# The last two weight groups of an up stage ordered by token half, and a new layout of the down stage's buffers

**Profiler page.** How to read it: one execution, slowest core, us unless ns; L and a number is a source line. 1 busy time by engine, 2 the same in 40 slices (tenths; PEclk the granted TensorE clock), 3 DMA queues, 4 the chain that set the end, 5 groups by cost and what they waited for, 6 DMA issues and landing times.

```text
span 3123.8 us, 51838 instructions; the slowest of 8 cores (3098.3 to 3123.8 us)
## 1 busy us (share of the span) xinstructions
PE 3041.6 (97%) x20144; PEld 1905.1 (61%) x20144; DVE 1804.9 (58%) x2718; ACT 800.6 (26%) x1179; POOL 167.0 (5%) x306
## 2 busy tenths in 40 slices
PE   6999999999999999999999999999989989999998
PEld 6878874444444444444444444444468878878887
DVE  2352226667665676657665676656655564745655
ACT  2221102233333333333333332333310111110201
POOL 2000000000000000000000000000010011010100
PEclk9999999999999999999999999999999999999999
DMA  9611398884555435554455535554486876878865
GB/s 148 104 47 29 64 177 248 249 210 88 98 116 118 95 85 118 115 115 90 100 116 114 100 83 116 115 115 91 115 273 192 258 242 209 289 217 249 283 216 176
DMA packets 154095, 467.00 MB, mean 149 GB/s; under 512 B 11392, under 2 KB 94464, under 8 KB 118784
## 3 DMA queue, kind: packets, MB, share of 16 engines
q0 software_dynamic: 36832, 186.83, 33.0%
q1 hardware_dynamic: 114000, 264.26, 25.7%
q10 hardware_dynamic: 3024, 12.58, 1.2%
HBM read 482.67 MB, written 109.05 MB: 189 GB/s over the span
## 4 chain that ended last, share of the span: by engine, by line
PE 91%; DMA 5%; DVE 2%; issue 1%; ACT 0%; POOL 0%; DVEq 0%; SPq 0%; ACTq 0%; POOLq 0%
PE bA L508 28%; PE dp L656 23%; PE bC L508 14%; PE bB L508 7%; PE av L445 7%; PE zp L488 6%; PE tw L522 2%; DMA ar<-hid 1%; DMA wr<-w2p 1%; PE sc L399 1%; PE av L364 1%; DMA xs<-xk 1%; PE tp L386 1%; PE pja L364 1%; DMA atd<-atr 1%
## 5 line engine op out<-in xcount | busy, mean ns | idle before, releaser
L508 PE MATMUL bA<-yr,wraw 128*128 128x512 f16 x2048 | 483.8, 379 | 0.0
L656 PE MATMUL dp<-wr,ar 128*128 128x256 bf16 x3072 | 423.3, 275 | 33.6 <-DVE as L918 27.4
L1187 ACT ACTIVATE snap<-bA 128x512 f32<-128x512 f32 x384 | 229.6, 598 | 811.1 <-PE bA L508 806.4
L508 PEld LDWEIGHTS bA<-yr,wraw 128*128 128x128 bf16 x2048 | 200.3, 98 | 241.4 <-issue 0.2
L656 PEld LDWEIGHTS dp<-wr,ar 128*128 128x128 bf16 x3072 | 302.1, 99 | 72.9 <-issue 36.1
L656 PE MATMUL dp<-wt,as 128*128 128x256 bf16 x2048 | 309.8, 275 | 0.0
L900 DVE TENSOR_TENSOR wt<-wr 128x1024 bf16<-128x1024 bf16 x128 | 88.2, 689 | 286.4 <-DMA wr<-w2p 176.0
L445 PE MATMUL av<-pt,xs 128*128 128x256 bf16 x2048 | 241.4, 273 | 6.2 <-ACT pt L1120 3.5
L508 PE MATMUL bB<-yr,wraw 128*128 128x512 f16 x1024 | 241.9, 379 | 0.0
L1265 ACT ACTIVATE pp<-dp 128x512 f32<-128x512 f32 x95 | 56.8, 598 | 682.9 <-PE dp L656 680.0
L962 DVE TENSOR_TENSOR snap<-snap,bC 128x512 f32<-128x512 f32 x128 | 87.6, 685 | 231.5 <-PE bC L508 231.4
(11 more groups left out here) (167 smaller groups left out, 4104.2 us busy)
## 6 DMA issues: line engine op xcount, KB each, us to landing
wr<-w2p SPq DMA_DIRECT2D x124, 1024.0 KB, 7.0
wraw<-w1tp POOLq DMA_DIRECT2D x32, 1024.0 KB, 8.8
wraw<-w3tp POOLq DMA_DIRECT2D x32, 1024.0 KB, 12.7
trx<-w2ch POOLq DMA_DIRECT2D x32, 1024.0 KB, 11.1
hid<-hst SPq DMA_DIRECT2D x64, 512.0 KB, 11.6
w2p<-tr SPq DMA_DIRECT2D x32, 1024.0 KB, 19.7
ar<-hid SPq DMA_DIRECT2D x48, 512.0 KB, 9.0
zb<-bo POOLq DMA_DIRECT2D x16, 1024.0 KB, 11.4
```

The costliest lines, as they stand in the source:

```text
L508: mm = t.matmul(bank[:], wk(k), yk(k), start=(first and k == 0), stop=(last and k == 7), skip_group_check=True)
L656: mm = t.matmul(bank[bk][:, col:col + 256], lhs, rhs, start=(kg == 0 and c == 0 and col == 0), stop=(kg == 7 and c == 3), skip_group_check ...
L1187: s.activation(snap[q % 2][:, idx, :], bank[:], AF.Copy).then_inc(s_snap, 1)
```

**Old kernel.**

| what | before |
|---|---|
| times of three runs | 3119.0, 3386.4, 3503.5 us (median 3386.36) |
| profiled execution: its own time | 3125.3 us |
| profiled execution: span of the slowest core | 3123.8 us |
| spans of the eight cores | 3098.3 to 3123.8 us |
| granted TensorE clock, mean of each core | 0.991 to 0.995 |
| TensorE busy with matmuls | 3041.6 us (97%) |
| VectorE, ScalarE busy | 1804.9 us (58%), 800.6 us (26%) |
| chain that ended last | TensorE 91%, DMA 5%, VectorE 2% |
| DMA | 467.00 MB, mean 149 GB/s |

**Task.**

```python
# x: (4, 4096, 2048); W1, W3: (8192, 2048); W2: (2048, 8192)
x = _layernorm(x + _L0_attn_ref(x, Ws, Wa, Wo, bo))
up_gate = jnp.einsum('bsd,hd->bsh', x, W1)
up_lin = jnp.einsum('bsd,hd->bsh', x, W3)
hidden = fwht(jax.nn.silu(up_gate) * up_lin)
x = _layernorm(x + jnp.einsum('bsh,dh->bsd', hidden, W2))
```

**Modification.** In the last four steps the order of weight group and token half is turned: (62, half 0), (63, half 0), (62, half 1), (63, half 1) instead of group 62 for both halves and then group 63. The sums of the weights of group 63 move to step 124, and `down_w(0)` to step 126. The buffers of the down stage get new places, the waits of its first loads are set anew to match, and `z` is laid out with the column block outermost. What is left out below is the indexing of `z` in the other places that use it.

```diff
-QORD = [(0, 0), (1, 0), (0, 1), (1, 1)] + [(r, tg) for r in range(2, 64) for tg in range(2)]
+QORD = [(0, 0), (1, 0), (0, 1), (1, 1)] + [(r, tg) for r in range(2, 62) for tg in range(2)] + \
+       [(62, 0), (63, 0), (62, 1), (63, 1)]
...
-        for i in range(4):
-            wr[i] = sb(SD, f"wr{i}", [128, 2, 2, 2, 4, 128], BF16)
-            if i < 3:
-                wt[i] = sb(SD, f"wt{i}", [128, 3, 2, 4, 128], BF16)
         ar, asum = [None] * 8, [None] * 8
-        for i in range(8):
-            asum[i] = sb(SD, f"as{i}", [128, 2, 3, 4, 128], BF16)
-            ar[i] = sb(SD, f"ar{i}", [128, 2, 4, 4, 128], BF16)
-        z = sb(SD, "z", [128, 2, 2, 2048], F32)
+
+        def place(names):
+            for name in names.split():
+                i = int(name[2])
+                if name[:2] == "wr":
+                    wr[i] = sb(SD, name, [128, 2, 2, 2, 4, 128], BF16)
+                elif name[:2] == "wt":
+                    wt[i] = sb(SD, name, [128, 3, 2, 4, 128], BF16)
+                elif name[:2] == "ar":
+                    ar[i] = sb(SD, name, [128, 2, 4, 4, 128], BF16)
+                else:
+                    asum[i] = sb(SD, name, [128, 2, 3, 4, 128], BF16)
+
+        place("wr0 wt0 wr1 wt1 ar0 as0 ar1 as1")
+        place("wr2 wt2 as2 as3 as4 ar4 wr3 ar5 ar6 ar2 ar3 ar7 as5")
         pp = sb(SD, "pp", [128, 2, 6, 256], F32)
+        place("as6 as7")
+        z = sb(SD, "z", [128, 4, 2, 2, 512], F32)
         p4 = sb(SD, "p4", [128, 256], F32)
...
-                                t.wait_ge(s_gate, gates_before(126))
+                                t.wait_ge(s_gate, 63)
+                                t.wait_ge(s_silu, 64)
...
-                if tg == 1 and 2 <= r + 1 < 64:
+                if tg == 1 and 2 <= r + 1 < 63:
                     w_sums(r + 1)
...
                 if q == 127:
-                    down_w(0)
+                    down_w(1)
...
                 if q == 0:
                     w_sums(1)
+                if q == 124:
+                    w_sums(63)
+                if q == 126:
+                    down_w(0)
...
-            down_w(1)
             down_a(0, 1)
...
-                c0 = db * 512
-                zz = z[:, pos, :, c0:c0 + 512]
+                zz = z[:, db, pos]
...
                 if u == 0 and b == 0:
-                    s.wait_ge(s_w2st, 32 * N_CHUNK)
+                    for i in range(2):
+                        s.wait_ge(s_hidst[i], 512)
...
                 s.wait_ge(s_o, n)
-                s.dma_start(out=d_out[j * 128:(j + 1) * 128, c0:c1],
-                            in_=z[:, k // 2, k % 2, c0:c1]).then_inc(s_out, 16)
+                s.dma_start(out=d_out[j * 128:(j + 1) * 128, 512 * c0:512 * c1].rearrange(
+                                "p (c x) -> p c x", x=512),
+                            in_=z[:, c0:c1, k // 2, k % 2, :]).then_inc(s_out, 16)
 
...
             g.wait_ge(s_p, 7 * 126)
+            w0_load(0)
+            w0_load(1)
             g.wait_ge(s_hidst[0], 16 * 31)
             a_load(0)
-            g.wait_ge(s_w2st, 32 * (N_CHUNK - 1))
-            for w, done in ((0, 1), (2, 4), (1, 6), (3, 7)):
-                g.wait_ge(s_p, 7 * 126 + done)
-                w0_load(w)
+            a_load(1)
+            g.wait_ge(s_p, 7 * 127)
+            w0_load(2)
+            g.wait_ge(s_hidst[0], 512)
+            g.wait_ge(s_p, 7 * 127 + 2)
+            a_load(2)
             g.wait_ge(s_p, 7 * 127 + 4)
-            a_load(1)
-            g.wait_ge(s_tw, 16 * (N_CHUNK - 1) + 4)
+            w0_load(3)
             a_load(3)
-            g.wait_ge(s_p, 7 * 127 + 6)
-            a_load(2)
+            g.wait_ge(s_p, 7 * 127 + 5)
+            a_load(4)
             g.wait_ge(s_p, 7 * 128)
             g.wait_ge(s_tw, 256)
-            a_load(4)
             a_load(5)
+            a_load(6)
+            a_load(7)
             g.wait_ge(s_gate, 64)
-            a_load(6)
-            for i in range(2):
-                g.wait_ge(s_hidst[i], 512)
-            a_load(7)
             for i in range(3):
                 g.wait_ge(s_y1s[i], 16 * (6 if i == 0 else 5))
             g.wait_ge(s_w2st, 32 * N_CHUNK)
```

More of the change, by code:

```diff
@@ L1013, in drain @@
                 for tt in range(2):
-                    q = v.bn_stats(bnst[:, 2 * pos + tt, db, :], z[:, pos, tt, c0:c0 + 512])
+                    q = v.bn_stats(bnst[:, 2 * pos + tt, db, :], z[:, db, pos, tt, :])
                 q.then_inc(s_dr, 2)
@@ L1019, in last_drain @@
                 u, d = 31, 9 * 31
-                zz = z[:, 1, :, 1536:2048]
+                zz = z[:, 3, 1]
                 P = pp[:, 1]
@@ L1076, in down_norm, with out_half @@
                                        ALU.mult, ALU.mult).then_inc(s_dln, 1)
-            def out_half(k, c0):
+            def out_half(k, c):
                 v.wait_ge(s_dln, 7 * 4 + 7)
-                v.tensor_scalar(z[:, k // 2, k % 2, c0:c0 + 1024], z[:, k // 2, k % 2, c0:c0 + 1024],
+                v.tensor_scalar(z[:, c:c + 2, k // 2, k % 2, :], z[:, c:c + 2, k // 2, k % 2, :],
                                 col(k, 6), col(k, 7), ALU.mult, ALU.add).then_inc(s_ov, 1)
-            down_w(1)
             down_a(0, 1)
@@ L1103, in _ @@
             out_half(3, 0)
-            out_half(3, 1024)
+            out_half(3, 2)
         @block.scalar
@@ L1281, in normalised @@
                 s.wait_ge(s_dln, 7 * c + 7)
-                s.activation(z[:, k // 2, k % 2, c0:c1], z[:, k // 2, k % 2, c0:c1], AF.Identity,
+                s.activation(z[:, c0:c1, k // 2, k % 2, :], z[:, c0:c1, k // 2, k % 2, :], AF.Identity,
                              bias=lns[:, k, 7:8], scale=lns[:, k, 6:7]).then_inc(s_o, 1)
@@ L1296, in _ @@
                 for k in range(4):
-                    normalised(T, k, 0, 2048)
+                    normalised(T, k, 0, 4)
             for u in range(24, 31):
@@ L1303, in _ @@
             read_bank(31, 1)
[L1304 to L1307, removed]
+            normalised(3, 0, 0, 4)
+            store(0, 0, 4, 13)
+            normalised(3, 1, 0, 4)
+            store(1, 0, 4, 14)
             root(4, 2, 4)
[L1309 to L1312, removed]
+            normalised(4, 2, 0, 2)
+            store(2, 0, 2, 15)
+            normalised(4, 2, 2, 4)
+            store(2, 2, 4, 16)
             s.wait_ge(s_out, 96)
@@ L1423, in out_store @@
                     g.dma_start(out=d_out[j * 128:(j + 1) * 128, c * 512:(c + 1) * 512],
-                                in_=z[:, k // 2, k % 2, c * 512:(c + 1) * 512]).then_inc(s_oc[c], 16)
+                                in_=z[:, c, k // 2, k % 2, :]).then_inc(s_oc[c], 16)
             def z_load(T, c):
@@ L1428, in z_load @@
                     n = 4 * T + k
-                    g.dma_start(out=z[:, k // 2, k % 2, c * 512:(c + 1) * 512],
+                    g.dma_start(out=z[:, c, k // 2, k % 2, :],
                                 in_=d_y1[n * 128:(n + 1) * 128, c * 512:(c + 1) * 512]
@@ L1524, in _ @@
                 sp.wait_ge(s_ov, n + 1)
-                sp.dma_start(out=d_out[j * 128:(j + 1) * 128, 1024 * n:1024 * (n + 1)],
-                             in_=z[:, 1, 1, 1024 * n:1024 * (n + 1)]).then_inc(s_out, 16)
+                sp.dma_start(out=d_out[j * 128:(j + 1) * 128, 1024 * n:1024 * (n + 1)].rearrange(
+                                 "p (c x) -> p c x", x=512),
+                             in_=z[:, 2 * n:2 * n + 2, 1, 1, :]).then_inc(s_out, 16)
     return nc
```

**Forecast.** Bound by TensorE almost everywhere, by DMA bandwidth at the seam between up and down stage. A gain of 9 us less a price of 1 us gives 8 us, from 3119.0 and 3125.3 to 3113 us, range 3098 to 3131.

**Effect.** Run time stayed within half a per cent, up by 0.2%.

| what | before | after |
|---|---|---|
| ratio after to before | | 1.002 (95% interval 1.0011 to 1.0029) |
| median of the runs compared | 3115.15 us (15) | 3122.95 us (9) |
| profiled execution: its own time | 3125.3 us | 3123.8 us |
| span of the slowest core / mean of eight | 3123.8 / 3112.3 us | 3122.2 / 3110.8 us |
| TensorE busy, slowest core | 3041.6 us | 3039.9 us |

The ratio says 0.2% slower, about 6 us (3 to 9). The medians of all 20 runs (3117.11 and 3284.95 us) also hold executions in which the cores of one die were slowed (in those with the change to a granted clock of 0.82 to 0.97), so they are not what is compared here.

A forecast was written before the change was run, and what follows sets the result against it.

The forecast's parts named there:

- TensorE's idle time at the seam between the up and the down stage, 12.9 us in all: Between up and down stage: idle of 2.5 and 8.3 us plus 2.1 us of clock cost; about 9 us come back.
- What bounds the seam: full DMA engines: From 2282.6 to 2320 us all 16 DMA engines are full, shares 1.01, 1.01 and 0.98, so DMA bandwidth is the bound.
- The fifth block lands some 5 us earlier: Down stage's fifth W2 block, landing 24.9 us after its issue before, comes some 5 us earlier, not 25; an estimate.
- four loads no longer wait for the last gate or store: At the seam, buffers freed 12 us earlier let four loads go out without that wait; listed as part of the gain.
- The prediction's own counter-case: Last weights land later, both last groups wait, bunched loads delay the fifth block just as long: about 3130 us; slower 0.03.
- The first idle of 2.5 us comes back: TensorE's idle in the first stretch of the seam, from 2282.6 us, goes; counted within the 9 us gain.
- The 0.8 us of the last eviction: Part of the 12.9 us at the seam, about 0.8 us, that stays under the new order.
- The price of about 1 us for the weights of the last group: End of up stage: weights needed 12.1 us sooner, sums end about 2244.5, product could start about 2243.8; wait about 1 us.
- The layout of the residuals and the smaller pieces of the last stores as nothing: Down stage: the new residual layout and 2 KB pieces in the last stores were taken to cost nothing.

**Why the prediction was wrong.**

The prediction was that TensorE's idle time at the seam between the up and the down stage, 12.9 us in all, would shrink by 9 us for a price of 1 us, to 3113 us. Measured were 3122.95 us against 3115.15 us of before, a ratio of 1.002 (1.0011 to 1.0029): about 6 us slower where 8 us faster was forecast. Within 2% was right, the direction was not.

**The main cause: the new load order put 1 MB that is needed later in front of the W2 block that TensorE waits for.** With the change, the activations of the eighth block, and the residuals behind them in GpSimd's queue, no longer wait for the last store of gated products. They went out by 2288.7 and from 2309 us on, before the fifth W2 block had landed, where before they went out about as it landed or after it, up to 2314.9 and 2317.3 us. With that one wait put back the fifth block landed 21.05 us after its issue instead of 27.6, the first eight blocks of the down stage took 53.0 us instead of 59.6, and the kernel's ratio to before was 0.999 (0.9979 to 1.0001). While the fifth block was on its way GpSimd's queue moved 4.15 MB before, 4.4 MB with the change and 3.1 MB with the wait back (means of eight cores): the earlier release took about 1 MB out of the front, and the eighth block's activations filled the place.

Step by step:

- *What bounds the seam: full DMA engines.* Half right. Their share was 1.0 there, before and after. But the fifth block was not held by the sum of all bytes: with the W2 blocks 4 to 7 in ScalarE's queue, and one step of the last transform done earlier, the fifth block landed in 12.2 us, the first eight blocks took 46.6 us, and the kernel was 0.29% faster than before (ratio 0.9971, 0.9957 to 0.9984). With the change they stood behind 1.5 MB of stores in SyncE's queue, which from 2284 to 2320 us got 35.5% of the engines' time beside 63.9% for GpSimd's. In the Trainium skill, "DMA: Bandwidth & Descriptors", section "Queues, rings and completion order", each DMA engine takes turns between the queues it has work for, packet by packet; the landings (27 us behind the stores, 10.8 to 14.7 us in a queue of its own) agree with that, and the 4.25 MB of SyncE's queue beside 6.44 MB of GpSimd's in these 36 us show that the queues did not get equal bytes.
- *The fifth block lands some 5 us earlier.* This step failed: it landed no earlier, 27.6 us after its issue against 25.6 and 26.7 us in two traces of before (means of eight cores). The prediction listed "four loads no longer wait for the last gate or store" as part of the gain. For the activations of the eighth block that was the loss. With the wait back the block landed 4.6 to 5.7 us earlier than before, which is the size that had been forecast for the rest of the change. The prediction's own counter-case, that the bunched loads delay the fifth block just as long, named this outcome at the seam, though its 3130 us was too long.
- *The first idle of 2.5 us comes back.* It did go, but was worth nothing: TensorE came to the fifth block sooner and waited there longer, one wait of 13.6 us instead of several of 10.7 us together. The 0.8 us of the last eviction stays, as forecast, but it lay ahead of the stretch from which the 12.9 us were added up, so it should not have been counted as a part of them. A wait ahead of a later wait on a fixed arrival is no gain.
- *The price of about 1 us for the weights of the last group.* The mechanism was right, with 0.3 to 0.9 us (mean 0.5). Missed was a second one: in the new order a step with gate products precedes the last transform steps on VectorE, and TensorE waits 1.2 to 1.4 us for them. The down stage started at 2283.1 instead of 2281.6 us. With one transform step done earlier this wait was gone; with the old order of steps both were.
- *The layout of the residuals and the smaller pieces of the last stores as nothing.* No cost was seen: the rest of the down stage took 753.5 to 756.6 us in the six traces with the new layout and 757.9 and 759.0 us in the two traces of before.

What stays open is the exact size of the loss. The two stages named lose 2 to 3 us (1.5 us at the start, 0.5 to 1.4 us in the first eight blocks), the rest of the down stage was 4 to 6 us shorter in the one trace of after, with 747 to 765 us from core to core, and the time is that of the slowest core. The mean over all eight cores, in the executions compared, was 3113.2 us with the change and 3110.7 to 3111.2 us for the kernel of before in three groups timed later, on two chips: about 2.3 us longer, as much as the two stages lose. But in those groups the median of the kernel of before was 3118.4 to 3120.1 us and not 3115.15, so this comparison holds the difference between groups too. The unchanged kernel, timed again as if it were new, had a ratio of 1.0011 (0.9994 to 1.0028). That the expected gain did not come, and why, is shown; that 6 us were lost to these causes alone is not.

**What to carry to other kernels.**

When a prefetch is allowed earlier, list what is in flight until the transfer that the critical engine waits for next has landed: a load that is needed 18 us later than another should not be issued ahead of it, and a wait that looks superfluous may be what keeps it behind. If a load with a deadline shares its queue with stores, give it another queue before anything else is tuned; and follow the change to the next block, since freeing one alone moved the wait to the one behind it. A new order of steps on TensorE also reorders the engine that feeds it, so look for the work that now runs first there.

**What the runs showed of the hardware.**

- With the 16 DMA engines at a share of 1.0, a load of 1 MB took 27 us in a queue behind 1.5 MB of stores and 10.8 to 14.7 us in a queue that was otherwise empty. In the Trainium skill, "DMA: Bandwidth & Descriptors", the section "Issuing engines are not separate DMA queues" says that starting DMAs from several engines saves only the time to start them, as all run on the same 16 engines. For one urgent load among others these runs differ: the queue in which it was issued set when it landed, and not only the time to start it.
- SyncE's instruction that issues a load takes 0.32 us as a rule, but for the fifth block, issued behind the two stores, it took 3.2 us on the slowest core after (2.0 to 3.9 us on the eight cores); the same load issued by ScalarE, in its own queue, took 0.33 us on all eight. Why SyncE's took so long was not tried. From the start of that load to 2341.8 us, ns min/median/max, after:

```profile
L1522 SPq DMA_DIRECT2D wr<-w2p x7: 319/320/3227, 2290.6 to 2341.8; - x7
```

- After, the granted clock was 0.56 over the ten us in which TensorE did nothing and 0.76 over the next ten, in which it did 62 matmuls in 8.1 busy us, where full pace (92 in 10 us) makes 75: a part of a stall is paid after it. These are means of two levels: in stretches of 2 us it is 1.00 (2.4 GHz) up to 2310, 0.50 (1.2 GHz) from 2312 to 2324, and 1.00 again from 2326. TensorE idled from 2308.8 and worked again from 2321.9.
